# The order table of a decoder's first cross attention: values in runs of one to three, key projections late in the group

## The edit

Only the table is another one; both have 13 S, 13 V and 32 M. A stretch of V, q, k, sum and out without an S or M inside is called a run here; in it TensorE works on 96- or 128-row products, and in S and M on 64-row ones.

```diff
     ORDER = (
-        "S0 M k0 k1 q M S1 S2 M M M V-2 V-1 copy out1 M M S3 M S4 stat0 M M M V0 sum V1 V2 recip0 M M S5 "
-        "stat1 M M S6 stat2 M M S7 stat3 M S8 M M V3 V4 V5 V6 recip1 recip2 M M S9 M M S10 M M S11 M "
-        "recip3 norm M V7 V8 V9 V10 out0 M M S12 M M").split()
+        "S0 M M copy S1 M M S2 M M V-2 V-1 q sum V0 recip0 V1 M M S3 M M S4 stat0 M M S5 stat1 M M S6 M M "
+        "recip1 S7 M V2 V3 recip2 V4 V5 recip3 V6 norm M M S8 M out0 out1 k1 k0 V7 M M S9 stat2 M M S10 "
+        "stat3 M M V8 V9 V10 M M S11 M M S12 M M").split()
```

## The computation

```python
def _L0_xattn_ref(x, cond, w_q, w_k, w_v, w_out, b_out):
    scale = D_HEAD ** (-0.5)                       # N_HEADS = 16, D_HEAD = 64
    q = (x @ w_q).reshape(B, SQ, N_HEADS, D_HEAD)  # x: 1 x 2048 x 256
    k = (cond @ w_k).reshape(B, SKV, N_HEADS, D_HEAD)  # cond: 1 x 1601 x 192
    v = (cond @ w_v).reshape(B, SKV, N_HEADS, D_HEAD)
    attn = jnp.einsum('bqhd,bkhd->bhqk', q, k) * scale
    attn = jax.nn.softmax(attn, axis=-1)
    out = jnp.einsum('bhqk,bkhd->bqhd', attn, v).reshape(B, SQ, N_HEADS * D_HEAD)
    return out @ w_out + b_out
```

## The kernel as it stood

| | before |
|---|---|
| median time, us | 3292.68 |
| profiled execution: its own time / its span, us | 3286.8 / 3284.8 |
| TensorE (PE) busy, whole span | 92% |
| VectorE (DVE) / ScalarE (ACT) / GpSimd (POOL) busy, whole span | 72% / 52% / 53% |
| one maximum piece reduced on VectorE (L1001), ns | 568 |
| one exponential of a score step on ScalarE (L1117), ns | 1025 |
| copy of the value sums on ScalarE (L1109), ns | 591 |
| query rounded on ScalarE (L1096) / its rest on VectorE (L995), ns | 599 / 692 |
| one reciprocal (L1023) / the product with all four (L1030) on VectorE, ns | 927 / 1493 |
| one addition on GpSimd (L854), ns | 2402 |

### Profiler output for the unedited kernel

One profiled execution on the slowest core, in us unless ns is written; L12 is line 12 of the kernel. 1 busy time (PEld: TensorE's weight loads), 2 busy tenths in 40 slices (PEclk: granted clock), 3 DMA queues, 4 the chain that ended last, 5 costly groups with the idle time before them and its releaser, 6 DMA issues. The chain is left out here.

```text
span 3284.8 us, 62753 instructions
## 1 busy us (share of the span) xinstructions
PE 3006.4 (92%) x24213; PEld 1823.3 (56%) x24213; DVE 2374.3 (72%) x4732; ACT 1705.6 (52%) x2102; POOL 1730.4 (53%) x1160
## 2 busy tenths in 40 slices
PE   7999999989999999999999925968989999999697
PEld 3666666654555555555555515846655444444356
DVE  5999999955677677676776574165429989999418
ACT  3888888843444444444444431222234767777641
POOL 5999999923878788887888801213460000000002
PEclk9999999999999999999999967978997999999898
DMA  2000000010000000000000074620021111210100
GB/s 70 10 2 2 2 2 2 28 41 18 4 1 4 1 4 4 1 4 1 4 1 1 1 241 146 181 85 0 1 46 18 19 19 19 31 24 2 35 6 33
DMA packets 65529, 91.51 MB, mean 28 GB/s; under 512 B 9585, under 2 KB 55538, under 8 KB 64370
## 3 DMA queue, kind: packets, MB, share of 16 engines
q1 hardware_dynamic: 61682, 83.17, 9.9%
q0 software_dynamic: 3072, 4.34, 0.7%
q10 hardware_dynamic: 512, 0.26, 0.0%
HBM read 62.34 MB, written 10.65 MB: 22 GB/s over the span
## 5 line engine op out<-in xcount | busy, mean ns | idle before, releaser
L1001 DVE TENSOR_REDUCE x0hm<-x0pM 128x1 f32<-128x400 f32 (+1 forms) x1024 | 539.6, 568 | 123.3 <-PE x0pM L896 110.5
L440 POOL TENSOR_SCALAR rows<-rows,mb 128x1024 bf16<-128x1024 bf16 x512 | 568.9, 1123 | 84.4 <-DVE rows L389 62.1
L451 ACT ACTIVATE prT<-pP 128x1024 bf16<-128x1024 bf16 x512 | 522.9, 1024 | 97.4 <-PE pP L329 75.5
L1474 DVE TENSOR_REDUCE x1hm<-x1pM 128x1 f32<-128x400 f32 (+1 forms) x1024 | 515.7, 567 | 28.7 <-PE x1pM L1367 19.2
L1593 ACT ACTIVATE x1pr<-x1pST 128x1024 f32<-128x1024 f32 (+1 forms) x416 | 408.3, 1022 | 175.8 <-PE x1pST L1419 173.2
L854 POOL TENSOR_TENSOR x0acc<-x0acc,o_nat 128x1024 f32<-128x1024 f32 (+1 forms) x175 | 420.3, 2402 | 47.9 <-ACT o_nat L1117 26.9
L854 POOL TENSOR_TENSOR x0acc<-x0acc,x0pr 128x1024 f32<-128x1024 f32 (+1 forms) x174 | 417.8, 2401 | 48.7 <-ACT x0pr L1117 26.8
L1117 ACT ACTIVATE o_nat<-x0pST 128x1024 f32<-128x1024 f32 (+1 forms) x208 | 212.2, 1025 | 282.2 <-PE x0pST L949 171.0
L1117 ACT ACTIVATE x0pr<-x0pST 128x1024 f32<-128x1024 f32 (+1 forms) x208 | 212.3, 1025 | 277.9 <-PE x0pST L949 169.6
L2706 POOL MEMSET f_tri<- 128x128 f32 x1 | 0.2, 210 | 635.1 <-POOLq L1272 635.1
L389 DVE TENSOR_SCALAR_CACHE_REDUCE rows<-pS,mx 128x1024 bf16<-128x1024 f32 x256 | 326.1, 1274 | 2.7 <-PE pS L318 1.0
(11 more groups left out here) (373 smaller groups left out, 5239.3 us busy)
## 6 DMA issues: line engine op xcount, KB each, us to landing
m_w<-in_moe_w1T SPq DMA_DIRECT2D x16, 1024.0 KB, 10.7
m_w<-in_moe_w2T SPq DMA_DIRECT2D x16, 1024.0 KB, 8.1
acc_d<-m_zero SPq DMA_DIRECT2D x8, 514.0 KB, 7.8
m_acc<-acc_d SPq DMA_DIRECT2D x8, 514.0 KB, 5.4
x1sq<-x1qh SPq DMA_DIRECT2D x32, 128.0 KB, 4.0
x1sk<-x1kh SPq DMA_DIRECT2D x32, 100.1 KB, 3.5
rows_d<-m_xr SPq DMA_DIRECT2D x1, 2176.0 KB, 7.8
g_xN<-in_x SPq DMA_DIRECT2D x1, 2048.0 KB, 8.3
```

The costliest lines, as they stand in the source:

```text
L440: nc.gpsimd.tensor_scalar(r, r, -1.0, mb[u][:, 0:1], ALU.mult, ALU.add).then_inc(s_df, 1)
L451: nc.scalar.activation(prT[u][:, half * 8:(half + 1) * 8, :], pP[half][:, :, :], ACT.Exp, scale=-1.0 / HD ** 0.5).then_inc(s_ex, 1)
L1001: emptied(nc.vector.tensor_reduce(hm[g % 2][:, a, t, i % 8 // 2:i % 8 // 2 + 1], bank(name)[:, 0:w], AX.X, ALU.max, negate=True), name)
L1474: emptied(nc.vector.tensor_reduce(hm[u % 2][:, a, t, i % 8 // 2:i % 8 // 2 + 1], bank(name)[:, 0:w], AX.X, ALU.max, negate=True), name)
```

## A guess before measuring

TensorE was taken to bound the stage. One run fewer (0.28 us) and pairing without doubled score steps (0.15) gave 0.43 us a group, times 32 is 14 us off: 3279 us, range 3264 to 3300.

## Timing with the edit

New time over old: 0.9977, so close to no change.

| | before | new table |
|---|---|---|
| median time, us | 3291.05 (13 runs, 3284.1 to 3296.47) | 3282.83 (13 runs, 3279.27 to 3289.05) |
| ratio to before, 95% interval | | 0.9977, 0.9969 to 0.9985 |
| profiled execution: its own time / its span, us | 3286.8 / 3284.8 | 3283.95 / 3282.0 |
| busy PE / DVE / ACT / POOL, whole span | 92 / 72 / 52 / 53% | 91 / 72 / 52 / 53% |

A forecast was written before the change was run, and what follows sets the result against it.

The forecast's parts named there:

- TensorE bounds the stage, so only the seams between its products can change.: In this stage: TensorE is busy all of the 100 us shown; products stay the same, so only seams can change.
- A run of values costs 0.28 us at its two ends; five runs become four.: At run ends: 0.10 us behind a run, 0.18 leading in; one run fewer saves 0.28 us in each group.
- Pairs of pieces and no doubled score steps bring another 0.15 us.: Among score steps: pieces pair more often and two doubled score steps go, estimated at another 0.15 us a group.
- VectorE just keeps up, and q's bank is free in time.: S3 to S7: VectorE 1.14 us a step, TensorE 1.11 to 1.2; q's bank emptied just before pieces behind V1.
- The rival of the forecast: ScalarE queue delays q's bank, then reciprocal: TensorE stops 1 us a group, adding 18 us, 3311 us; slower: chance 0.17.
- The copy holds back an exponential, but q and sum cover it.: At S1: its exponential waits until V-1 is done, but q and sum keep TensorE about 2.6 us, so V1 is ready.

## Looking back

### Why the prediction came out right in direction, and too large

**The outcome.** The forecast was 3279 us, 14 us off the 3292.68 known then; measured were 3282.83 us, 8.2 us off 3291.05. The main cause of the gain is that TensorE changes its tile shape 11 times in a group and not 13: both output halves now stand behind the transpose, which uses the same full tile, where each stood alone behind values before. By the rows, the outputs and the transpose fell from 2.32 to 2.05 us a group, while q in its new place stayed at 1.91; the values and sums around q rose by 0.15 and the score steps and pieces fell by 0.15. The group fell from 33.40 to 33.13 us, and 30 groups gave 6.9 us of the stage's 7.2. That shape changes cost was shown by moving one output half of the new table between V8 and V9: no new wait, still four runs, two changes more, 0.34 us more in the run's rows, 0.36 us a group and 11 us in all (3294.12 us).

**"TensorE bounds the stage, so only the seams between its products can change."** Right. The mean group and the time agree in all kernels: against the new table, 0.36 us more a group gave 11 us, 1.01 (an output half between V3 and V4) gave 33, and 1.84 (q at the end of its run) gave 56. It was incomplete, as waits can come back, and there were kernels in which they outweighed any seam.

**"A run of values costs 0.28 us at its two ends; five runs become four."** The size was near, 0.16 to 0.17 us for each change of shape, 0.33 for two, but the rule was wrong. The forecast let the run of k and q vanish without a cost inside the run that took q in. q has a full tile and values a 64-column one, so its two outer ends only became two inner seams. That the count of runs gave nearly the right term is luck: elsewhere in the table the outputs lost two changes of shape that the forecast hadn't counted. The Trainium skill, TensorEngine Tiling (Array Packing), Key Properties, says that changing the tiling mode, and not just the tile, drains TensorE; by that rule it is the changes that count, wherever they stand in a run. The trace agrees, with 0.17 us for each of two changes added inside a run and 0.16 for one taken out.

**"Pairs of pieces and no doubled score steps bring another 0.15 us."** This step failed; it was an estimate with no row behind it. With 0.33 us for two changes of shape, and 0.27 us measured in the group compared, nothing is left for it, rather 0.06 us the other way. The rows hint at why: a single piece among score steps took 0.00 to 0.09 us before, from its start to the next, so a pair at 0.18 is no cheaper. And what the forecast calls two doubled score steps is one place in the old table, S1 S2. Score steps and pieces did lose 0.15 us, but one of the five places where pieces lead into another shape is gone, and two pieces take 0.28 us there and 0.18 elsewhere; the values and sums rose by as much as they lost. This term is nearly the whole gap between 0.43 us forecast and 0.27 measured. Pairing by itself was not tried.

**"VectorE just keeps up, and q's bank is free in time."** Right for this table, and close: with q moved 2.7 us later, to the end of the same run, a group rose by 1.84 us and the kernel took 3338.87 us. Some 0.8 us of that are waits for q's bank and behind it; 1.1 us come from the product with the reciprocals, which then took 2.82 us and not 1.24. With k and q moved alone in the old table, behind out1, two changes of shape were saved and the kernel was still 21 us slower than before (3312.6 us). So the gain belongs to the whole table: q early in a run, with sums and values behind it, is what hides the emptying of its bank. The rival of the forecast, q's bank and then a reciprocal ahead of the pieces stopping TensorE by 1 us a group, didn't happen here; with q at the end of its run stops of that size came, in part from another cause.

**"The copy holds back an exponential, but q and sum cover it."** Right where there is a q. Putting the copy back left the mean group at 34.40 us and shortened only the last two groups, by 1.4 us. The last group of the new table takes 30.94 us, 2.0 more than before, and in it TensorE waits 1.38 us for GpSimd ahead of the sums, which now come before V0. With the copy put back that wait is 0.40 and the group 29.95: half of the 2.0 us is the early copy, and the other half was not taken apart. The forecast multiplied by 32 and didn't look at the group without filler.

**Not forecast:** 2.5 us were gained before the first S12, about what the last group and the end gave back, so that the two nearly cancel. Both kernels have a stretch there in which the granted clock is 0.50 of full speed (1.2 GHz against 2.4). Busy times and clock in short windows, columns as in the busy rows of the 100 us stretch (PE, PEld, DVE, ACT, POOL, clock), before:

```profile
784.00:788.00 4.00, 3.69 (x13) 2.58 (x14) 3.52 (x8) 1.09 (x1) 0.00 (x0) 0.74 0.00 0
788.00:790.00 2.00, 2.00 (x6) 0.84 (x3) 0.58 (x1) 1.02 (x1) 0.00 (x0) 0.50 0.00 0
790.00:792.00 2.00, 2.00 (x3) 0.67 (x2) 0.00 (x0) 0.00 (x0) 0.00 (x0) 0.50 0.00 0
792.00:794.00 2.00, 2.00 (x5) 0.91 (x4) 0.69 (x1) 0.60 (x1) 0.00 (x0) 0.82 0.00 0
```

and with the new table:

```profile
784.00:788.00 4.00, 3.37 (x11) 1.26 (x10) 3.11 (x7) 1.88 (x2) 0.00 (x0) 0.95 0.00 0
788.00:790.00 2.00, 2.00 (x11) 2.00 (x13) 1.16 (x3) 0.00 (x0) 0.00 (x0) 0.50 0.00 0
790.00:792.00 2.00, 2.00 (x17) 2.00 (x16) 1.25 (x3) 1.25 (x2) 0.00 (x0) 0.74 0.00 0
```

Before, the key projections fell into it, eight matmul rows in 5.60 us, not 3.54; now score steps and pieces do. By the clock of these windows the stretch lasts 6.8 us before and 3.4 now. At half the clock that is 1.7 of the 2.5 us, an estimate from these windows. In the profiles of all six other orders that were run it lasts 3.4 us too, and from the first piece to the first S12 they take 70.5 to 71.5 us, against 73.1 before and 70.6 with the new table. So it may well belong to the old table, the only one with the key projections right behind the first S0; but there is one profile of each, and why the clock came back sooner was not tested.

### What to carry to other kernels

On a TensorE that is never idle, count how often the stream changes tile shape (rows, columns, full), not how often the kind of work changes, and put products of one shape side by side. Before moving a unit, follow its PSUM bank to the engine that empties it and count what TensorE does until it needs that bank again: a change of shape here was worth 0.17 us, and the waits that a move brought 0.2 to 1.8 us a group. Measure the period of one group by a row that occurs once in it; it settles a question that busy shares don't show. And look at the first and last groups apart, where the filler is missing.

### What the runs showed of the hardware

The product of the reciprocals on VectorE, 128x512 from two tensors in SBUF, is not one duration. This is its row in the new table and then with q at the end of its run, groups of instructions, 900 to 1700 us:

```profile
L1030 DVE TENSOR_TENSOR x0on<-x0oc,x0rc 128x512 f32<-128x512 f32 x23 | 28.3, 1232 | 0.8
```

```profile
L1030 DVE TENSOR_TENSOR x0on<-x0oc,x0rc 128x512 f32<-128x512 f32 x22 | 59.7, 2714 | 0.7
```

It waits for the addition on GpSimd (L854, 2.37 us) that is running when it starts. In the group with q at the end of its run, a product starts at 1058.06; the second of two additions from 1055.44 on ends at 1060.33, and the product at 1060.88, 0.55 us later. In the new table a product starts at 1046.68 and the addition ends at 1047.36; the product ends at 1047.92, again 0.55 later. The same holds for every whole product in the traces of all eight kernels, but for three: it ends 0.55 to 0.56 us behind that addition. The three took 0.69 us. One, with an output half between V3 and V4, had no addition running beside it; the two with q at the end of its run started in the last 0.1 us of an addition, and there it was the next addition that took longer, 2.71 and 2.74 us. The Trainium skill, SBUF — State Buffer, Who interferes with whom, says that a VectorE instruction with two SBUF inputs contends with a GpSimd instruction that reads SBUF, and that the order of issue decides which one blocks; the trace agrees. So the product took 0.69 to 2.85 us by when it started, and starting 1.6 us earlier in an addition made it 1.6 us longer.
